# Reordered engine programs of an eight-core decoder layer, with the values of a head group taken one by one

**Trace summary.** One profiled execution on the slowest core, in us unless ns is written; L12 is line 12 of the kernel. 1 busy time (PEld: TensorE's weight loads), 2 busy tenths in 40 slices (PEclk: granted clock), 3 DMA queues, 4 the chain that ended last, 5 costly groups with the idle time before them and its releaser, 6 DMA issues.

```text
span 119.9 us, 3143 instructions; the slowest of 8 cores (114.6 to 119.9 us)
## 1 busy us (share of the span) xinstructions
PE 104.0 (87%) x1281; PEld 65.8 (55%) x1281; DVE 89.0 (74%) x161; ACT 68.9 (57%) x110; POOL 19.7 (16%) x34
## 2 busy tenths in 40 slices
PE   4999896599999999999999989989976929589930
PEld 1356463377575677667567557555744413279820
DVE  5756576843879959988995997979999977535841
ACT  4024304939654988978889777769789401015500
POOL 5301000001001004050000620000282020104621
PEclk9999999859999999999999999999999995999998
DMA  1841997000699860027000062000530000000001
GB/s 29 213 154 44 183 174 237 2 4 1 149 157 350 153 120 4 6 50 137 0 0 3 8 126 55 0 4 7 108 72 0 0 0 0 0 5 0 3 0 44
DMA packets 5517, 7.80 MB, mean 65 GB/s; under 512 B 544, under 2 KB 4608, under 8 KB 5504
## 3 DMA queue, kind: packets, MB, share of 16 engines
q0 software_dynamic: 896, 3.15, 15.6%
q1 hardware_dynamic: 4176, 4.06, 11.7%
q10 hardware_dynamic: 432, 0.39, 1.0%
HBM read 7.41 MB, written 0.13 MB: 63 GB/s over the span
## 4 chain that ended last, share of the span: by engine, by line
PE 54%; DVE 19%; DMA 16%; issue 6%; ACT 2%; POOL 1%; POOLq 0%; DVEq 0%
PE psum L947 9%; DMA w_sb<-in_w_ffn 8%; DMA xT<-in_xT 7%; PE psum L1056 6%; PE psum L1011 6%; PE psum L951 5%; PE psum L930 5%; PE psum L1111 5%; PE psum L901 3%; PE psum L1071 2%; PE psum L1004 2%; PE psum L996 2%; PE psum L1019 2%; PE psum L1065 2%; DVE stats L656 2%
## 5 line engine op out<-in xcount | busy, mean ns | idle before, releaser
L574 ACT ACTIVATE probs<-psum 128x1024 f32<-128x1024 f32 x24 | 24.3, 1021 | 10.0 <-PE psum L962 6.6
L712 DVE TENSOR_REDUCE neg_max<-psum 128x4 f32<-128x1024 f32 x16 | 19.2, 1218 | 3.1 <-PE psum L947 3.0
L947 PE MATMUL psum<-kq 32*128 32x256 f32 x128 | 16.2, 400 | 0.1
L962 PE MATMUL psum<-kq 32*128 32x256 f32 x128 | 16.2, 402 | 0.0
L901 PE MATMUL psum<-group_b 128*128 128x512 bf16 x37 | 12.7, 510 | 1.5 <-DVE group_b L682 1.5
L1056 PE MATMUL psum<-probs,v_aug 128*32 128x256 f32 (+1 forms) x256 | 11.9, 328 | 0.0
L715 DVE TENSOR_REDUCE neg_max<-psum 128x8 f32<-128x1024 f32 x8 | 9.7, 1221 | 2.9 <-PE psum L951 2.9
L947 PEld LDWEIGHTS psum<-kq 32*128 32x128 f32 x128 | 9.6, 184 | 3.1 <-issue 2.8
L930 PE MATMUL psum<-mask_b,ident_b 64*64 64x256 bf16 (+2 forms) x96 | 9.9, 280 | 1.1 <-issue 0.6
L939 PE MATMUL psum<-maskT_b,ident_b 64*64 64x128 bf16 (+2 forms) x96 | 10.1, 281 | 0.2 <-ACT probs L574 0.2
L962 PEld LDWEIGHTS psum<-kq 32*128 32x128 f32 x128 | 9.6, 184 | 1.0 <-issue 0.9
(11 more groups left out here) (150 smaller groups left out, 193.8 us busy)
## 6 DMA issues: line engine op xcount, KB each, us to landing
w_sb<-in_w_ffn POOLq DMA_DIRECT2D x3, 512.0 KB, 9.3
w_sb<-w_delta POOLq DMA_DIRECT2D x3, 512.0 KB, 4.6
xT<-in_xT SPq DMA_DIRECT2D x4, 256.0 KB, 5.0
ctx_sb<-in_ctx SPq DMA_DIRECT2D x4, 256.0 KB, 9.2
x_sb<-in_x SPq DMA_DIRECT2D x4, 256.0 KB, 8.7
w_third<-in_w_third SPq DMA_DIRECT2D x1, 320.0 KB, 4.3
wqT<-in_w_query SPq DMA_DIRECT2D x2, 128.0 KB, 4.4
kq<-negT SPq DMA_DIRECT2D x16, 2.0 KB
```

What stands on the lines that cost most here:

```text
L574: nc.scalar.activation(dst, src, ACT.Exp, scale=SCALE).then_inc(exp_done, 1)
L712: nc.vector.tensor_reduce(to, src.rearrange("p (j v t) -> p j v t", j=2, v=2), AX_X, ALU.max, negate=True).then_inc(max_done, 1)
L947: ins = nc.tensor.matmul(bank(k + j)[:, T * v:T * (v + 1)], q_sb[rows, v, b, m, P:T], k_sb[rows, v, b, m], start=False, stop=True, skip_gr ...
L962: ins = nc.tensor.matmul(bank(k + j)[:, T * v:T * (v + 1)], k_sb[rows, v, b, m, 0:P], q_sb[rows, v, b, m], start=False, stop=True, skip_gr ...
```

**Starting point.**

| | before |
|---|---|
| median of 2 runs | 121.96 us (121.74 to 122.19) |
| the profiled execution: time | 121.73 us |
| its span (slowest core, core 6) | 119.9 us |
| spans of cores 0, 2, 5, 7 | 114.6, 114.8, 115.1, 115.2 us |
| spans of cores 4, 3, 1, 6 | 117.1, 118.7, 119.2, 119.9 us |
| busy on core 6: PE, DVE, ACT, POOL | 104.0, 89.0, 68.9, 19.7 us |
| granted TensorE clock, core 6, of full speed | 0.967 mean; 0.5 in two of the 40 slices of the span |

**Reference program.**

```python
# x: (4, 256, 256); 16 heads of 16; latent width 64; hidden width 1024
def attention(x, Wq, Wdkv, Wuk, Wuv, Wo):
    k_eff = (Wq.T @ Wuk).reshape(16, 16, 64)
    v_eff = transpose((Wuv.T @ Wo.T).reshape(64, 16, 16), (1, 0, 2))
    c_kv = x @ Wdkv.T
    q_lat = einsum('bhts,hsl->bhtl', (x @ Wq.T by heads), k_eff)
    attn = softmax(causal(einsum('bhtl,bkl->bhtk', q_lat, c_kv) / 4))
    return einsum('bhtl,hld->bhtd', einsum('bhtk,bkl->bhtl', attn, c_kv), v_eff)  # heads side by side

def cross(x, ctx):          # both quantized to fp8 by their largest absolute value over the whole tensor
    return einsum('bmk,bkn->bmn', fp8_quant_dequant(x), fp8_quant_dequant(ctx)) + bias

def ffn(x, w_gate_up, w_proj):   # weights in bf16, ternary: scale = mean |w| of each 64, q in {-1, 0, 1}
    gate, up = split(x @ ternary(w_gate_up).T)
    return rms_norm(silu(gate) * up) @ ternary(w_proj).T

x = layernorm(x + attention(x, ...))
x = layernorm(x + cross(x, ctx))
x = layernorm(x + ffn(x, ...))
```

**Modification.** The word lists of four engines are reordered. In ScalarE's, `veff` and `k:1` now stand before `wA:0`, and `q:1` before `wS:0:0`; `neg:0` stays behind `wA:0`. In TensorE's, `q:1` and `V:0` now stand before the first `wS`. The values of batches are taken by head group ("PV" 0 to 15), still copied and transposed in pairs, except the last pair, whose two groups are copied, transposed, divided and reduced apart (parts 7 and 8). `sta:3` is split, with a new step `end:3`. Filler counts go from 12, 11, (8, 6) to 11, 15, (10, 8). In the last layer `sum:0` moves one place forward on VectorE and `mid:1` two places back on TensorE.

```diff
 
+PARTS_OF_Y = tuple((2 * pair, 2 * pair + 2) for pair in range(2 * B - 1)) + ((4 * B - 2, 4 * B - 1), (4 * B - 1, 4 * B))
+FIRST_LAST_PART = 2 * B - 2
+LAST_PARTS = len(PARTS_OF_Y) - FIRST_LAST_PART
+
 WAVES = {"SS": "SS", "W": "ST", "TT": "TT"}
...
 PE_ORDER = """
-keT:0@5 ckv:0@3 q:0:0@6 keT:1@5 k:0:0@2 k:0:1 q:0:1 SS:0:1@4,0 ckv:1@6 SS:2:3@2,4 SS:4:5@0,6 k:1:0@3 k:1:1 veff@5 wS:0:0@4
-M:0@2 wS:0:1@1 wS:0:2@3 wS:0:3@0 q:1:0@2 M:1@6 q:1:1 V:0@6 V:1@7 W:6:0@2,4 W:7:1@6,0 W:8:2@2,4 W:9:3@0,6 W:10:4@2,4
-W:11:5@6,0 ckv:2@4 PV:0@5 PV:1@1 wS:1:0@2 M:2@6 YT:0@5 wS:1:1@7 q:2:0@3 wS:1:2@6 YT:1@1 wS:1:3@0 q:2:1 k:2:0@5 k:2:1 q:3:0@4
-M:3@6 q:3:1 W:12:6@6,2 W:13:7@4,0 W:14:8@2,6 W:15:9@4,0 W:16:10@6,2 PV:2@0 ckv:3@1 W:17:11@4,6 k:3:0@0 k:3:1 wS:2:0@2 M:4@3
-PV:3@7 YT:2@3 wS:2:1@6 ctxmax@4 wS:2:2@5 M:5@0 YT:3@2 xoT@3 wS:2:3@6 V:2@7 W:18:12@4,0 W:19:13@2,6 W:20:14@4,0 W:21:15@6,2
-W:22:16@4,0 PV:4@3 M:6@2 W:23:17@6,0 V:3@3 M:7@0 TT:18:19@6,4 PV:5@2 TT:20:21@6,0 YT:4@4 YT:5@5 TT:22:23@6,2 PV:6@0 YT:6@1
-PV:7@6 YT:7@1
+ckv:0@5 keT:0@6 q:0:0@0 keT:1@3 k:0:0@6 k:0:1 q:0:1 SS:0:1@4,2 ckv:1@6 veff@1 SS:2:3@4,6 k:1:0@2 k:1:1 SS:4:5@0,4 M:0@7
+q:1:0@2 q:1:1 V:0@0 wS:0:0@4 wS:0:1@3 M:1@7 wS:0:2@2 wS:0:3@1 V:1@6 W:6:0@4,2 W:7:1@0,6 W:8:2@2,4 W:9:3@0,6 W:10:4@2,4
+W:11:5@0,6 ckv:2@5 PV:0@4 PV:1 PV:2@1 PV:3 wS:1:0@3 YT:0@2 M:2@7 wS:1:1@0 q:2:0@5 wS:1:2@2 YT:1@6 wS:1:3@3 q:2:1 k:2:0@7
+k:2:1 q:3:0@4 M:3@0 q:3:1 W:12:6@6,2 W:13:7@4,0 W:14:8@6,2 W:15:9@0,4 W:16:10@6,2 ckv:3@5 PV:4@4 W:17:11@0,6 PV:5 wS:2:0@2
+M:4@5 wS:2:1@3 ctxmax@7 k:3:0@6 V:2@4 k:3:1 PV:6@2 PV:7 wS:2:2@5 YT:2@0 M:5@1 wS:2:3@6 YT:3@2 xoT@3 W:18:12@0,4 W:19:13@2,6
+W:20:14@0,4 W:21:15@2,6 W:22:16@4,0 V:3@7 M:6@6 W:23:17@0,2 PV:8@6 PV:9 M:7@0 PV:10@4 TT:18:19@2,0 YT:4@5 PV:11 TT:20:21@2,6
+YT:5@1 PV:12@5 PV:13 TT:22:23@2,0 YT:6@4 PV:14@5 YT:7@1 PV:15@3 YT:8@1
 """.split()
...
 ACT_ORDER = """
-keT:0 ckv:0 keT:1 k:0 q:0 ckv:1 wA:0 k:1 neg:0 veff wS:0:0 wS:0:1 neg:1 wS:0:2 q:1 wS:0:3 V:0 V:1 exp:0 exp:1 exp:2 exp:3
-exp:4 exp:5 wA:1 yT:0 ckv:2 yT:1 neg:2 wS:1:0 wS:1:1 wS:1:2 wS:1:3 q:2 k:2 neg:3 q:3 exp:6 exp:7 own exp:8 exp:9 wA:2 yT:2
-ckv:3 exp:10 exp:11 k:3 neg:4 wS:2:0 yT:3 wS:2:1 neg:5 wS:2:2 wS:2:3 xoT V:2 exp:12 exp:13 dist:0 exp:14 exp:15 exp:16 yT:4
-neg:6 exp:17 V:3 neg:7 cq exp:18 exp:19 yT:5 exp:20 exp:21 dist:1 exp:22 yT:6 exp:23 whole dist:2 yT:7
+ckv:0 keT:0 keT:1 k:0 q:0 ckv:1 veff k:1 wA:0 neg:0 q:1 wS:0:0 neg:1 wS:0:1 wS:0:2 wS:0:3 V:0 V:1 exp:0 exp:1 exp:2 exp:3
+exp:4 exp:5 wA:1 yT:0 ckv:2 yT:1 wS:1:0 neg:2 wS:1:1 wS:1:2 wS:1:3 q:2 k:2 neg:3 q:3 exp:6 exp:7 own exp:8 exp:9 wA:2 ckv:3
+exp:10 exp:11 yT:2 wS:2:0 wS:2:1 neg:4 V:2 k:3 yT:3 wS:2:2 neg:5 wS:2:3 xoT exp:12 dist:0 exp:13 exp:14 exp:15 exp:16 V:3
+neg:6 cq exp:17 neg:7 yT:4 dist:1 exp:18 exp:19 yT:5 exp:20 exp:21 yT:6 exp:22 exp:23 yT:7 dist:2 yT:8 whole
 """.split()
...
 DVE_ORDER = """
-q:0 k:0:1 max:0 max:1 max:2 max:3 max:4 cmax:0 max:5 cmax:1 cmax:2 cmax:3 cspread wB:0 max:6 max:7 max:8 max:9 wT:0 max:10
-max:11 wO:0 wU:0 norm:0 wC:0 norm:1 wB:1 wT:1 sta:0 max:12 max:13 max:14 wO:1 max:15 max:16 wU:1 wC:1 max:17 own norm:2
-ctxmax norm:3 wB:2 max:18 max:19 max:20 far:0 nrm:0 max:21 wO:2 max:22 max:23 wT:2 wU:2 wC:2 cq sta:1 norm:4 norm:5 far:1
-nrm:1 sta:2 norm:6 gs:6 norm:7 gs:7 sta:3 far:2 nrm:2 nrm:3
+q:0 k:0:1 max:0 max:1 max:2 max:3 max:4 max:5 cmax:0 cmax:1 cmax:2 cmax:3 cspread wB:0 max:6 max:7 max:8 max:9 wT:0 max:10
+max:11 wO:0 wU:0 norm:0 wC:0 norm:1 wB:1 wT:1 sta:0 max:12 max:13 max:14 max:15 max:16 own wO:1 wU:1 max:17 ctxmax wC:1
+norm:2 norm:3 wB:2 max:18 max:19 far:0 max:20 nrm:0 max:21 sta:1 max:22 max:23 cq wO:2 norm:4 wT:2 wU:2 norm:5 far:1 wC:2
+nrm:1 sta:2 norm:6 gs:6 norm:7 gs:7 norm:8 gs:8 sta:3 end:3 far:2 nrm:2 nrm:3
 """.split()
...
 POOL_ORDER = """
-res:0 rs:0 wD:0 res:1 wD:1 wD:2 rs:1 xoT res:2 rs:2 rs:3
+wD:0 res:0 rs:0 wD:1 res:1 xoT rs:1 res:2 wD:2 rs:2 rs:3
 """.split()
...
 ACT_STEPS, DVE_STEPS, POOL_STEPS, SP_STEPS = ([split_word(word)[0] for word in order] for order in (ACT_ORDER, DVE_ORDER, POOL_ORDER, SP_ORDER))
+
+
+def part_of(group):
+    return next(i for i, (first, end) in enumerate(PARTS_OF_Y) if first <= group < end)
 
...
                 use((kind, n[0]), banks[0], 1 if n[0] else 2)
+        elif kind == "PV":
+            if banks:
+                use((kind, part_of(n[0])), banks[0], 1)
         elif banks:
...
 HIDDEN_ACT = (("silu", 0), ("silu", 1), ("hi", 0), ("silu", 2), ("hi", 1), ("mid", 0), ("sq", 2), ("mid", 1))
-HIDDEN_DVE = (("h", 0), ("h", 1), ("rest", 0), ("h", 2), ("rest", 1), ("sum", 0), ("sum", 1), ("lo", 1))
+HIDDEN_DVE = (("h", 0), ("h", 1), ("rest", 0), ("sum", 0), ("h", 2), ("rest", 1), ("sum", 1), ("lo", 1))
 HIDDEN_POOL = (("sq", 0), ("sq", 1), ("lo", 0))
 
-HIDDEN_PE = (("hi", 0), ("hi", 1), ("mid", 0), ("whole", 2), ("mid", 1), ("sum", 0), ("sum", 1), ("sq", 2), ("lo", 1), ("lo", 0))
+HIDDEN_PE = (("hi", 0), ("hi", 1), ("mid", 0), ("whole", 2), ("sum", 0), ("sum", 1), ("sq", 2), ("mid", 1), ("lo", 1), ("lo", 0))
 LATE_WEIGHTS = 1
-START_FILL, END_FILL, TAIL_FILL = 12, 11, (8, 6)
+START_FILL, END_FILL, TAIL_FILL = 11, 15, (10, 8)
 
...
         rstd = sb("rstd", [P, NT + 2])
-        last_stats = sb("last_stats", [P, QB, 2, 6])
+        last_stats = sb("last_stats", [P, QB, LAST_PARTS, 6])
         last_ends = sb("last_ends", [P, 2, GROUPS, QB])
...
 
+        def of_part(n):
+
+            first, end = PARTS_OF_Y[n]
+            if end - first == 2:
+                return slice(0, 2 * T)
+            ip = V_GROUPS[first % GROUPS][1]
+            return slice(ip * T, (ip + 1) * T)
+
+        def channels_of_part(n):
+            first, end = PARTS_OF_Y[n]
+            m = first % GROUPS // 2
+            if end - first == 2:
+                return slice(2 * m, 2 * m + 2)
+            ip = V_GROUPS[first % GROUPS][1]
+            return slice(2 * m + ip, 2 * m + ip + 1)
+
         tok = lambda b: slice(b * T, (b + 1) * T)
...
                 elif kind == "res":
-                    pool.wait_ge(y_done, 2 * (n + 1))
+                    pool.wait_ge(y_done, part_of(GROUPS * n + GROUPS - 1) + 1)
                     pool.wait_ge(ld["x"], 16 * B)
...
                 elif kind == "yT":
-                    act.wait_ge(PV_full, 8 * n + 8)
-                    if n >= 2:
-                        act.wait_ge(YT_full, n - 1)
-                    copy_out(yT_sb[:, n % 2], bank(USES[("PV", n)][0]), yT_done)
+                    first, end = PARTS_OF_Y[n]
+                    pair, cols = first // 2, of_part(n)
+                    act.wait_ge(PV_full, 4 * end)
+                    if pair >= 2:
+                        act.wait_ge(YT_full, part_of(2 * pair - 3) + 1)
+                    copy_out(yT_sb[:, pair % 2, cols], bank(USES[("PV", n)][0])[:, cols], yT_done)
                 elif kind == "dist":
...
                 elif kind == "norm":
-                    b, pair = divmod(n, 2)
+                    first, end = PARTS_OF_Y[n]
+                    b, groups = first // GROUPS, end - first
                     dve.wait_ge(YT_full, n + 1)
-                    y = bank(USES[("YT", n)][0]).rearrange("p (h d) -> p h d", d=VW)
-                    nc.vector.reciprocal(rden[:, n % 2], y[:, :, HS]).then_inc(rden_done, 1)
+                    y = bank(USES[("YT", n)][0])[:, 0:groups * T].rearrange("p (h d) -> p h d", d=VW)
+                    of_rden = rden[:, n % 2, 0:groups * QB * 4]
+                    nc.vector.reciprocal(of_rden, y[:, :, HS]).then_inc(rden_done, 1)
                     dve.wait_ge(rden_done, n + 1)
-                    of_pair = y_sb[:, b, 2 * pair:2 * pair + 2]
+                    of_y = y_sb[:, b, channels_of_part(n)]
                     nc.vector.tensor_tensor(
-                        of_pair.rearrange("p g t (h d) -> p (g t h) d", d=HS), y[:, :, 0:HS],
-                        rden[:, n % 2].rearrange("p (h o) -> p h o", o=1).to_broadcast([P, 2 * QB * 4, HS]), ALU.mult).then_inc(y_done, 1)
+                        of_y.rearrange("p g t (h d) -> p (g t h) d", d=HS), y[:, :, 0:HS],
+                        of_rden.rearrange("p (h o) -> p h o", o=1).to_broadcast([P, groups * QB * 4, HS]), ALU.mult).then_inc(y_done, 1)
                     if b == B - 1:
...
                         dve.wait_ge(ld["x"], 16 * B)
-                        of_x = by_group(x_sb[:, QB * b:QB * (b + 1)])[:, 2 * pair:2 * pair + 2]
-                        nc.vector.tensor_tensor(of_pair, of_pair, of_x, ALU.add).then_inc(last_resid_done, 1)
+                        of_x = by_group(x_sb[:, QB * b:QB * (b + 1)])[:, channels_of_part(n)]
+                        nc.vector.tensor_tensor(of_y, of_y, of_x, ALU.add).then_inc(last_resid_done, 1)
                 elif kind == "gs":
-                    pair = n % 2
-                    of_pair = y_sb[:, B - 1, 2 * pair:2 * pair + 2]
-                    dve.wait_ge(last_resid_done, pair + 1)
+                    i = n - FIRST_LAST_PART
+                    of_y = y_sb[:, B - 1, channels_of_part(n)]
```

(65 more changed lines are left out.)

**Effect.** The kernel now needs 1.8% more time.

| | before | after |
|---|---|---|
| median | 121.49 us (120.18 to 122.19, 10 runs) | 124.15 us (122.36 to 125.7, 11 runs) |
| ratio after / before | | 1.0184, 95% interval 1.0132 to 1.0235 |
| the profiled execution: time | 121.73 us | 124.72 us |
| its slowest core | 119.9 us | 122.9 us |
| its fastest core | 114.6 us | 115.9 us |

The changed kernel is 1.8% slower, about 2.2 us.

What follows compares the result with a forecast made beforehand. The prediction took the slowest core to be bound early by ScalarE's order, not by work. From 121.96 us: 3.5 off for the start, 1.0 off for clock and second shifts, 0.5 back in the tail, about 118.0 us, between 116.3 and 120.3.

Steps and rivals of the forecast that it cites:

- The start: Before the first score wave on late-chunk cores: ScalarE fills its idle wait, wave near 25.5 us, 3.5 us earlier.
- the second shifts: Shifts after batch 0's first, late on the slowest core; their gain shares one 1.0 us term with TensorE's clock.
- The clock: TensorE before the first wave: has work instead of waiting, so its clock holds; 1.0 us off together with the second shifts.
- The tail: End of attention: splitting the last pair costs VectorE 0.3 us; the sum has 0.5 us back.
- The fillers: Ten for eight near the end: free at full clock, 0.9 us at half clock, which was held less likely.
- The last layer: Reordered last layer: worth a few tenths of a us at most.
- The other way: Strongest slower case: waves stay where they were, tail loses 0.3 us, half-clock fillers 0.9 us; 123.2 us.

**Why the prediction was wrong.**

The main cause: the reordered start brings TensorE sooner to a place of its program whose instructions have not arrived. TensorE's instructions come in packets of 16,384 bytes. The one needed in front of the last T scores of batch 0 shares the DMA engines with xT (512 KB), x (1 MB) and the second weight chunk (512 KB). On four of eight cores of the profiled execution it landed at 33.6 to 35.8 us while TensorE ran dry at 34.4 to 34.6 us; it goes on only 1.2 to 1.5 us after the landing, so it stood still for 0.45 to 2.64 us. On the slowest core its granted clock then fell to 0.50, and the late packet cost 6.2 us in all: 2.37 us of standing still, 3.1 us of half clock, and 0.7 us for the last four matmuls, which ran by themselves. The proof is the changed kernel with only the start of the last two of those loads, x and the weight chunk, moved a few microseconds later: all eight cores ran through, and it took 120.45 us instead of 124.15, ratios to before 0.9949 and 1.0184. That is 2.9 us for 2.2 us of measured loss. In the kernel before the same later loads were worth only 0.4 us. Which of the two loads delays the packet, and when it is asked for, stays open.

- **The start, 3.5 us off.** Foreseen: ScalarE fills its wait for the first weight chunk with steps whose data are ready, and the first score wave comes near 25.5 us on cores with a late chunk, instead of 28.98. Measured: 25.27 us on a core whose chunk landed at 20.17 us, 3.7 us sooner than on the slow core before. The mechanism and the size were right. The failed step is the next one, taken without a word: that 3.5 us at the first wave are 3.5 us at the end. The sum had no term for instructions that come late. The stop behind it took them back. With the new start alone put into the old kernel the time was 122.82 us, ratio 1.0121, and with the same start and held loads 120.04 us, ratio 0.988.
- **It was visible before.** The three cores with the late start needed 10.6 to 10.9 us from the first wave to the values (28.98 to 39.86 on the slowest), the others 10.08 (24.94 to 35.02). The spans of the slowest and the fastest core differed by 5.3 us and their first waves by only 4.0; the prediction put the rest down to the second shifts and the clock. 0.8 us of it was the same stop, ended 1.4 us after its packet had landed at 36.8 us, and 0.4 us was half clock under the fillers near the end. There the late start hid the late packet; a start 3.7 us sooner laid it bare.
- **The clock, with the second shifts 1.0 us off.** Foreseen: TensorE has work instead of a wait, so its clock holds. The second shifts have no size of their own in the sum, and no run separates them. In front of the first wave the clock held, on all eight cores; before, three cores ran 3.4 us at 1.2 GHz there. But the new stop of 2.37 us was followed by 6.8 us at 1.2 GHz on the slowest core. There the loss was moved and doubled.
- **The tail, 0.5 us back.** Foreseen: splitting the last pair of head groups costs VectorE 0.3 us, which stands in the sum as 0.5 without a word on the difference. Too small. On cores without a stop the stretch from the first wave to the last reductions of the attention grew from 68.27 us (24.94 to 93.21) to 69.59 us (24.48 to 94.07), 1.3 us. Of it 0.84 us is one wait on all eight cores that the prediction did not have: TensorE comes to the same place of batch 3 at the same time, 40.6 us behind the first wave, and waits there 1.16 us instead of 0.32 for VectorE's first row maximum of that batch. VectorE starts that maximum 0.75 us later (40.54 us against 39.79 us behind the first wave), as the values that it divides shortly before come later in the new order (36.79 us against 35.15). Near the end the rest was lost. No run puts these orders back alone. The last reduction did shrink, from 0.73 us to 0.46 us, but there are now two of them and VectorE does them one after the other.
- **The fillers.** Foreseen: ten for eight cost nothing at the full clock and 0.9 us at half, which the fuller order makes less likely. Right: from the spread of the maximum to the hidden layer it took 7.22 us on all eight cores, and ten fillers took 2.32 us and were done ahead of VectorE's steps at that place. Before, it took 7.22 us on six cores and 7.64 us on the other two, one of them the slowest, whose clock was halved there for 3.41 us. So this part gained 0.4 us on the slowest core. The case of half clock with ten fillers did not come in any trace.
- **The last layer, a few tenths at most to gain.** It cost 0.44 us, 0.2 us of it by its two orders: with them put back, the stretch fell from 9.35 us to 9.15 us.
- **The other way, 123.2 us.** It had the first waves stay where they were and the longer fillers cost 0.9 us at half clock. Its size was near, its story was not: the waves came 3.7 us sooner, and the fillers cost nothing.

Without the late packet the changed kernel is 0.5% faster than before, not 3%: 1.7 us of the rest (1.3 and 0.44) and the shifts of batch 1, which wait behind the held x loads for 3.67 us on a slow core, take most of the 3.5 us.

The Trainium skill, page "Runtime: NRT & Kernel Launch", section "Instruction fetch mechanics", says that engines refill their instruction memory in blocks of 16 KiB, 256 instructions, and that crossing a block costs a queue bump that is mostly hidden. The trace agrees on the size: ten packets of 16,384 bytes in a program of 2 x 1,288 matmul and weight load instructions. 2,576 is ten blocks of 256 and a little more. It agrees with "mostly" on the four cores of the changed kernel where the packet landed by 32.1 us; the other four stopped for 0.45 to 2.64 us, and one core of the kernel with 33 matmuls more for 4.16 us.

**What to carry to other kernels.**

When bulk loads overlap a dense stretch of TensorE, check that the engine has its instructions too: idle time of "issue" in the middle of a run without semaphores, at the same instruction on several cores, that ends 1.1 to 1.6 us after an instruction packet lands. Bringing work forward without its loads, or loads forward into a stretch that was free, can lay such a wait bare; starting loads that are needed late a few microseconds later took it away here, but put small transfers that lie behind them at risk. And when two groups of cores differ by more at a late point than at an early one, find the extra microsecond before building on the difference; it was the clue here.

**What the runs showed of the hardware that I had not expected.**

- An idle stretch does not always halve the clock: 2.37 us without a matmul on one core were followed by 6.83 us at 1.2 GHz, 2.64 us on another by none. The windows of that other core:
```profile
core 2: us, PE busy (x) PEld busy (x) DVE busy (x) ACT busy (x) POOL busy (x), PEclk, DMA share, GB/s
34.40:37.00 2.60, 0.00 (x0) 0.00 (x0) 2.60 (x3) 0.00 (x0) 0.53 (x1) 1.00 1.05 289
```
With the new start alone, stops of 1.86, 2.13, 2.47 and 2.95 us were followed by 3.41, 6.83, 3.41 and 6.83 us at 1.2 GHz, and one of 0.76 us by none.
- Thirty-three matmuls more at the very start of a program moved a stop 32 matmuls forward in the work and gave stops of 0.64, 0.64 and 4.16 us; so the position of a piece of code in the instruction stream decides what such a stop cuts into, and it shifts with every instruction put ahead.
- Transfers of 2 to 4 KB took 3.67 us and 6.96 us when x loads were in flight.
